# Scaling gathered rows in place, and splitting three tiles in one operation each, in a graph convolution kernel

## The chip, the cores and the metric

The kernel runs on one core of a Trainium2 chip. The metric is the time of one execution on the device, in microseconds. A core has five engines that work through their own instruction streams and meet at semaphores: TensorE (PE, matmuls), VectorE (DVE), ScalarE (ACT), GpSimd (POOL) and SyncE (SP, which only issues transfers here).

## The reference

A graph layer is followed by a mixture-of-experts FFN. The part around the change is the graph layer, over 3125 nodes of 256 features, 53125 edges sorted by destination, and 16 relations.

```
def gnn(h, weight, norm, src, dst, rel_type):
    transformed = jnp.einsum('ni,rio->rno', h, weight)
    msg = transformed[rel_type, src] * norm
    return jax.ops.segment_sum(msg, dst, num_segments=h.shape[0])

x = x + gnn(layernorm(x), weight, edge_weight, src, dst, edge_type)
x = x + ffn(layernorm(x)[None], ...)[0]
```

The FFN routes all tokens by one softmax over 8 experts, takes the top two, computes `gelu(x W1 + b1) W2 + b2` for each, sums them by weight, adds x and applies a layer norm with gamma and beta.

## The kernel before

The kernel sums before it transforms: for each destination node and relation it sums the normalised source rows times the edge's norm, and multiplies that sum by the relation's weights afterwards. Edges go in 416 tiles of 128. Three tiles are a group, and there are 139 groups (`NGR`), the loop from about 35 to 595 us. After the loop come the rest of the transforms and the FFN.

In the loop, for each group `gr`:

- **GpSimd** gathers the three source rows per partition by indirect transfers into `gath` (L421), a ring of 12 tiles. It waits until the low parts of group `gr - 4` are made.
- **ScalarE** runs `split_hi(gr)` (L553): it multiplies each gathered tile by its column of norms and rounds it to fp32r into `hi` (L558, 256 columns, one operation per tile). Then it runs `evacuate(gr - 1)` (L561): it waits for `carried`, and copies the finished sums of the group before from PSUM into `ring` (L571). Where the window crosses the end of the ring there are two copies, L570 and L571, by the table `CROSSES`; it marks 31 groups. Some groups also have `root` (L575) and `keep` (L581), small steps of a finished token tile.
- **VectorE** runs `choose(gr)` (L818: a 0/1 matrix `sel` by comparison), three times `split_lo` (L824: gathered row times norm, minus `hi`, as `lo`), and `carry(gr - 1)` (L834: adds the node that the last group left open into the new sums; it waits for `summed` of group `gr - 1` and for `evacuated` of group `gr - 2`). For each of the 25 token tiles, the steps of a layer norm stand between these: `add_messages` (L840), `spread` (L845), `moments` (L850), `half_variance`, `invert` (L858), `refine`, `refined`, `normalise` (L874), each in a fixed group after the tile is transformed.
- **TensorE** runs `sum_group(gr)` (L1162: for each tile `hi` and `lo`, two halves each, against `sel`, into one of two pairs of PSUM banks) and then up to six units of `transform` (L1179), whose number per group is the table `PLAN`. It is 6 in most groups from group 8 on. The trace counts two matmuls for one unit.

The order on each engine is the order of the code. What crosses from one engine to another goes by counting semaphores: `gathered`, `hi_ready`, `lo_ready`, `sel_ready`, `summed`, `carried`, `evacuated`. In `carry`, the register that addresses the ring is loaded before the waits (L830), as in `evacuate` (L564).

Of the kernel before, what the change touches and what calls it, by code (L numbers as in the profile page):

```python
# [5 lines left out]
F32 = mybir.dt.float32  # L6
# [3 lines left out]
ALU = mybir.AluOpType  # L10
ACT = mybir.ActivationFunctionType
# [21 lines left out]
GT = 3  # L33
NGR = -(-N_TILES // GT)
# [72 lines left out]
def gnn_ffn(nc, x_in, src_in, dst_in, rel_in, norm_in, w_in, wr_in, br_in, w1_in, b1_in, w2_in, b2_in,  # L107
# [6 lines left out]
    with ctx:  # L114
# [8 lines left out]
        def at(name, shape, dtype, offset):  # L123
            return nc.alloc_sbuf_tensor_at(name, shape, dtype, offset=offset)
# [4 lines left out]
        def sem(name):  # L129
            return ctx.enter_context(nc.semaphore(name))  # L130
# [58 lines left out]
        norm_flat = norm_col[:].rearrange("p c j -> p (c j)")  # L189
# [35 lines left out]
        g = at("g", [P, 2, 2, TG], F32, r_agg + 49152)  # L225
# [17 lines left out]
        gath = at("gath", [P, 4 * GT, D], F32, r_edge)  # L243
        hi = at("hi", [P, 2 * GT, D], F32R, r_edge + 12288)
        lo = at("lo", [P, 2 * GT, D], F32R, r_edge + 18432)
# [21 lines left out]
            sem("dst_ready"), sem("w0_ps"), sem("flag_cols"), sem("flag_ps"), sem("places_ready"),  # L267
            sem("keys_ready"), sem("flag_ready"))
        gathered = [sem(f"gathered{k}") for k in range(4 * GT)]
        hi_ready, lo_ready, sel_ready = sem("hi_ready"), sem("lo_ready"), sem("sel_ready")  # L270
        summed, carried, evacuated, crossed = sem("summed"), sem("carried"), sem("evacuated"), sem("crossed")
        transformed = sem("transformed")
        x1_ready, stat2_ready, mv2_ready, root_ready, rec_ready, m_ready, y_ready = (
# [29 lines left out]

        def tiles_of(g):
            return range(GT * g, min(GT * g + GT, N_TILES))

        def sums(g):
            return ps[:, 2 * (g % 2):2 * (g % 2) + 2, :]
# [6 lines left out]
        def nop_waits(engine):  # L315
            engine.nop(nofuse=True)
# [64 lines left out]
        def _(pool):  # L381
# [32 lines left out]
            pool.wait_ge(idx_ready_sem, 1)  # L414
            for gr in range(NGR):
                if gr >= 4:
                    pool.wait_ge(lo_ready, GT * (gr - 4) + GT)
                nop_waits(pool)
                for j in tiles_of(gr):
                    slot = j % (4 * GT)  # L420
                    nc.gpsimd.indirect_dma_start(  # L421
                        out=gath[:, slot, :], out_offset=None, in_=xn_d,
                        in_offset=bass.IndirectOffsetOnAxis(ap=idx_flat[:, j:j + 1], axis=0)
                    ).then_inc(gathered[slot], 16)
# [3 lines left out]
            with pool.If(general):  # L428
# [6 lines left out]
                with pool.Fori(0, NT) as t:  # L435
                    with pool.Fori(0, NCH) as c:
# [6 lines left out]
                        for k in range(CT):  # L443
                            nc.gpsimd.indirect_dma_start(
                                out=fb_gath[:, k, :], out_offset=None, in_=xn_d,
# [64 lines left out]
        def _(act):  # L510
# [42 lines left out]
            def split_hi(gr):  # L553
                if gr >= 2:
                    act.wait_ge(summed, gr - 1)
                for j in tiles_of(gr):
                    act.wait_ge(gathered[j % (4 * GT)], 16 * (j // (4 * GT)) + 16)
                    nc.scalar.activation(hi[:, j % (2 * GT), :], gath[:, j % (4 * GT), :], ACT.Copy,  # L558
                                         scale=norm_flat[:, j:j + 1]).then_inc(hi_ready, 1)

            def evacuate(gr):  # L561
                n = GN_LAST if gr == NGR - 1 else GN
# [47 lines left out]
            with act.If(general):  # L610
                with act.Fori(0, NT) as t:
                    with act.Fori(0, NCH) as c:
                        for k in range(CT):
# [4 lines left out]
                                                 scale=norm_col[:, bass.ds(c, 1), k]).then_inc(fb_split_hi, 1)  # L618
# [69 lines left out]
        def _(dve):  # L688
# [3 lines left out]
            V = nc.vector  # L692
# [20 lines left out]
            def biases(b):  # L713
# [32 lines left out]
                                   in1=rel_col[:].rearrange("p c j -> p (c j)"), op0=ALU.mult, op1=ALU.add  # L746
# [5 lines left out]
            for i in range(GT):  # L752
                n = len(range(i, N_TILES, GT))
                V.scalar_tensor_tensor(out=win_flat[:, i:N_TILES:GT], in0=key_flat[:, i:N_TILES:GT],
                                       scalar=float(-N_RELS * PLACE[i]), in1=w0[:, 0:n], op0=ALU.add,
                                       op1=ALU.subtract).then_inc(keys_ready, 1)
            dve.wait_ge(keys_ready, GT)

            def places():
                p0, wraps, pl = fl_row[:, 0, 0:NGR], fl_row[:, 1, 0:NGR], fl_row[:, 2, 0:NGR]  # L760
                after(V.tensor_scalar(p0, w0[0:1, :], 1.0 / N_RELS, float(N_NODES - 1), ALU.mult, ALU.min))
                after(V.tensor_scalar(wraps, p0, float(RN), None, ALU.is_ge))
                for m in range(2, -(-N_NODES // RN)):
                    after(V.scalar_tensor_tensor(out=wraps, in0=p0, scalar=float(RN * m), in1=wraps, op0=ALU.is_ge,
                                                 op1=ALU.add))
                after(V.scalar_tensor_tensor(out=pl, in0=wraps, scalar=float(-RN), in1=p0, op0=ALU.mult, op1=ALU.add))
                V.tensor_copy(place0[:], pl).then_inc(dve_meta, 1)
                V.tensor_scalar(place1[:], pl, float(FRONT - RN), float(FRONT - GN), ALU.add, ALU.max).then_inc(dve_meta, 1)
                meta[0] += 2
                dve.wait_ge(dve_meta, meta[0])  # L770
                dve.sem_inc(places_ready, 1)
# [42 lines left out]
            def choose(gr):  # L814
                n = len(tiles_of(gr))
                if gr >= 2:
                    dve.wait_ge(summed, gr - 1)
                V.tensor_tensor(sel[:, gr % 2, 0:n, :], iota[:].unsqueeze(1).to_broadcast([P, n, WK]),  # L818
                                win_flat[:, GT * gr:GT * gr + n].unsqueeze(2).to_broadcast([P, n, WK]), ALU.is_equal
                                ).then_inc(sel_ready, 1)  # L820

            def split_lo(j):
                dve.wait_ge(hi_ready, j + 1)
                V.scalar_tensor_tensor(out=lo[:, j % (2 * GT), :], in0=gath[:, j % (4 * GT), :],  # L824
                                       scalar=norm_flat[:, j:j + 1], in1=hi[:, j % (2 * GT), :].bitcast(F32),
                                       op0=ALU.mult, op1=ALU.subtract).then_inc(lo_ready, 1)

            def carry(gr):

# [17 lines left out]
            def moments(t):  # L847
                dve.wait_ge(stat2_ready, t + 1)
                nop_waits(dve)
                V.bn_aggr(mv2[:, t % 2, :], stat2[:, t % 2, :]).then_inc(mv2_ready, 1)  # L850
# [27 lines left out]
            for gr in range(NGR):  # L878
                choose(gr)
                if gr == 0:  # L880
                    places()
                tiles = tiles_of(gr)
                split_lo(tiles[0])
                for t in range(NT):
                    if gr == DONE_AT[t] + 3:
                        moments(t)
                    if gr == DONE_AT[t] + 4:
                        refined(t)
                split_lo(tiles[1])
                for t in range(NT):  # L890
                    if gr == DONE_AT[t] + 3:
                        half_variance(t)
                    if gr == DONE_AT[t] + 4:
                        normalise(t)
                if gr < NGR - 1:
                    split_lo(tiles[2])
                for t in range(NT):
                    if gr == DONE_AT[t] + 2:
                        add_messages(t)
                    if gr == DONE_AT[t] + 3:  # L900
                        invert(t)
                if gr > 1:
                    carry(gr - 1)
                for t in range(NT):
                    if gr == DONE_AT[t] + 2:
                        spread(t)
                    if gr == DONE_AT[t] + 3:
                        refine(t)
                if gr == 1:
                    misses()  # L910
                if gr == 4:
                    dve.wait_ge(flag_ps, 1)
                    V.tensor_scalar(flag[:, 0:1], bank[6][0:1, 64:65], 0.5, None, ALU.is_gt).then_inc(flag_ready, 1)
# [32 lines left out]
            with dve.If(general):  # L946
                dve.wait_ge(fb_const, 2)
                dve.wait_ge(fb_x, 32)
                with dve.Fori(0, NT) as t:
                    with dve.Fori(0, NCH) as c:  # L950
                        for k in range(CT):
# [6 lines left out]
                                                   in1=fb_hi[:].bitcast(F32), op0=ALU.mult, op1=ALU.subtract  # L958
# [28 lines left out]
            def token_lo(gi, b):  # L987
# [10 lines left out]
                                          in1=br[:], op0=ALU.mult, op1=ALU.add))  # L998
# [116 lines left out]
        def _(pe):  # L1115
# [34 lines left out]
            def sum_group(gr):  # L1150
                if gr >= 2:
                    pe.wait_ge(evacuated, gr - 1)
                pe.wait_ge(sel_ready, gr + 1)
                tiles = tiles_of(gr)
                for i, j in enumerate(tiles):
                    pe.wait_ge(lo_ready, j + 1)
                    first, last = i == 0, i == len(tiles) - 1
                    n = WINS[i] * N_RELS
                    cols = slice(PLACE[i] * N_RELS, PLACE[i] * N_RELS + n)
                    for part in (hi, lo):  # L1160
                        for h in range(KH):
                            done = mm(sums(gr)[:, h, cols], part[:, j % (2 * GT), h * P:(h + 1) * P],  # L1162
                                      sel[:, gr % 2, i, 0:n], start=first and part is hi, stop=last and part is lo,
                                      skip_group_check=True)
                done.then_inc(summed, 1)
# [153 lines left out]
```

## Time and profile before

| | us |
|---|---|
| median of three runs | 799.17 |
| lowest, highest | 796.98, 799.46 |
| profiled execution: time | 799.41 |
| profiled execution: span in the trace | 797.6 |

| engine | busy us | share of the span |
|---|---|---|
| TensorE matmuls | 720.7 | 90% |
| TensorE weight loads | 664.9 | 83% |
| VectorE | 511.3 | 64% |
| GpSimd | 483.4 | 61% |
| ScalarE | 437.0 | 55% |

The span of the trace is a little shorter than the time of the execution, since some work lies around it. A share is an average over the whole program; how the engines stand to each other in the loop is read from the rows further below. An engine that is busy 97% of a stretch can still be followed closely by another that would become the bound with little more work.

### The profile page before, as it was taken

The numbers are of one execution on the slowest core, as the hardware profiler recorded it, in microseconds if no ns is written. First come the engines' busy times: TensorE is split into PE (matmuls) and PEld (weight loads), VectorE is DVE, ScalarE is ACT, GpSimd is POOL, SyncE is SP. The second block draws the span as 40 slices with busy tenths as digits, with TensorE's granted clock in tenths as the row PEclk, the third lists the DMA queues.
The fourth block names the chain that finished last, engine by engine and source line by source line (L and its number), as shares of the span: only waits on it lengthen the run. The fifth ranks groups of instructions, "written<-read, shape, count | busy, mean of one in ns | idle before, by whom it ended". The sixth has DMA issues, their size and how long they took to land.

```text
span 797.6 us, 14514 instructions
## 1 busy us (share of the span) xinstructions
PE 720.7 (90%) x4571; PEld 664.9 (83%) x4571; DVE 511.3 (64%) x1210; ACT 437.0 (55%) x916; POOL 483.4 (61%) x512
## 2 busy tenths in 40 slices
PE   1259999999999999999999999999999599999993
PEld 1158988998998999899899989989997499999993
DVE  6487657666775766776576576666651467767763
ACT  5346566566556656656665665665550465544550
POOL 5467777776776777677677777767700063443441
PEclk9999999999999999999999999999999799999997
DMA  8953333333333333333333333333314100000000
GB/s 263 327 152 106 103 100 100 104 102 94 104 102 92 100 104 102 93 100 103 96 100 106 98 96 105 101 93 103 103 47 173 54 2 28 13 27 26 26 13 30
DMA packets 38623, 75.64 MB, mean 95 GB/s; under 512 B 7918, under 2 KB 22782, under 8 KB 38554
## 3 DMA queue, kind: packets, MB, share of 16 engines
q0 software_dynamic: 19968, 54.55, 23.7%
q1 hardware_dynamic: 18074, 19.41, 7.4%
q10 hardware_dynamic: 512, 0.85, 0.4%
q8 instruction: 32, 0.52, 0.3%
q14 instruction: 37, 0.30, 0.1%
HBM read 68.30 MB, written 6.48 MB: 94 GB/s over the span
## 4 chain that ended last, share of the span: by engine, by line
PE 65%; DVE 10%; issue 8%; ACT 7%; ACTq 4%; DMA 3%; DVEq 1%; POOL 1%; SPq 0%; POOLq 0%
PE ps L1179 30%; PE ps L1162 16%; PE ps L1122 6%; PE ps L1123 6%; PE ps L1124 6%; DVE lo L824 6%; ACT hi L558 3%; ACTq L564 2%; ACTq L569 2%; DMA x<-in_x_dram 1%; DVE ps L834 1%; ACT xn L536 1%; ACT acc L581 1%; ACT ring L571 1%; DVEq L830 1%
## 5 line engine op out<-in xcount | busy, mean ns | idle before, releaser
L421 POOL DMA_INDIRECT gath<-xn_d,idx_col x416 | 406.1, 976 | 151.6 <-issue 110.1
L1179 PE MATMUL ps<-w,ring 128*128 128x256 f32 (+1 forms) x1600 | 369.5, 381 | 0.0
L1179 PEld LDWEIGHTS ps<-w,ring 128*128 128x128 f32 (+1 forms) x1600 | 293.2, 189 | 39.5 <-issue 0.2
L824 DVE SCALAR_TENSOR_TENSOR lo<-gath,norm_col,hi 128x256 fp32r<-128x256 f32 x416 | 184.0, 481 | 131.8 <-ACT hi L558 131.8
L1162 PE MATMUL ps<-sel,hi 128*128 128x176 f32 (+2 forms) x832 | 193.8, 315 | 38.1 <-DVE lo L824 37.9
L571 ACT ACTIVATE ring<-ps 128x896 f32 (+1 forms) x139 | 129.9, 935 | 164.4 <-DVE ps L834 164.0
L558 ACT ACTIVATE hi<-gath,norm_col 128x256 fp32r<-128x256 f32 x416 | 180.4, 501 | 14.7 <-DMA gath<-xn_d,idx_col 14.6
L1162 PEld LDWEIGHTS ps<-sel,hi 128*128 128x128 f32 x832 | 139.5, 199 | 49.2 <-issue 42.5
L1162 PE MATMUL ps<-sel,lo 128*128 128x176 f32 (+2 forms) x832 | 171.2, 288 | 0.0
L818 DVE TENSOR_TENSOR sel<-iota,ps 128x816 fp32r<-128x816 f32 (+1 forms) x139 | 138.0, 993 | 0.0
L1162 PEld LDWEIGHTS ps<-sel,lo 128*128 128x128 f32 x832 | 133.9, 199 | 0.0
L668 ACT ACTIVATE g<-ps,b1s 128x256 f32<-128x256 f32 x104 | 43.4, 468 | 63.8 <-PE ps L1124 59.4
L834 DVE TENSOR_TENSOR ps<-ps,ring 128x32 f32<-128x32 f32 x138 | 29.8, 216 | 62.1 <-PE ps L1162 45.6
L1045 DVE TENSOR_TENSOR g_lo<-g,g_hi 128x512 fp32r<-128x512 f32 x52 | 50.6, 996 | 24.4 <-ACT g_hi L674 24.4
L1122 PE MATMUL ps<-xs_hi,w_lo 128*128 128x256 f32 x208 | 60.1, 289 | 0.5 <-issue 0.5
L1123 PE MATMUL ps<-xs_lo,w_hi 128*128 128x256 f32 x208 | 59.9, 288 | 0.0
L1124 PE MATMUL ps<-xs_hi,w_hi 128*128 128x256 f32 x208 | 59.9, 288 | 0.0
L570 ACT ACTIVATE ring<-ps 128x896 f32 x31 | 28.6, 922 | 54.9 <-DVE ps L834 54.9
L1123 PE MATMUL ps<-w_lo,g_hi 128*128 128x256 f32 x200 | 56.6, 283 | 0.0
L1122 PE MATMUL ps<-w_hi,g_lo 128*128 128x256 f32 x200 | 56.6, 283 | 0.0
L1124 PE MATMUL ps<-w_hi,g_hi 128*128 128x256 f32 x200 | 56.6, 283 | 0.0
L453 POOL TENSOR_TENSOR var_eps<-mv,eps 128x2 f32<-128x2 f32 (+1 forms) x13 | 2.5, 194 | 81.3 <-DVE mv L1064 81.3
(150 smaller groups left out, 584.6 us busy)
## 6 DMA issues: line engine op xcount, KB each, us to landing
gath<-xn_d,idx_col POOLq DMA_INDIRECT x416, 2.8
w<-in_L_gnn_weight_dram SPq DMA_DIRECT2D x16, 256.0 KB, 5.9
w_all<-in_L_ffn_W_dram SPq DMA_DIRECT2D x8, 512.0 KB, 7.7
out_dram<-o SPq DMA_DIRECT2D x12, 256.0 KB, 2.1
x<-in_x_dram SPq DMA_DIRECT2D x2, 640.0 KB, 8.0
xn_d<-xn SPq DMA_DIRECT2D x2, 640.0 KB, 3.6
w_raw<-in_L_ffn_W_dram SPq DMA_DIRECT2D x2, 512.0 KB, 4.1
x<-in_x_dram SPq DMA_DIRECT2D x1, 768.0 KB, 8.2
```

The lines of the kernel that those rows point to most:

```text
L421: nc.gpsimd.indirect_dma_start(out=gath[:, slot, :], out_offset=None, in_=xn_d, in_offset=bass.IndirectOffsetOnAxis(ap=idx_flat[:, j:j + 1 ...
L558: nc.scalar.activation(hi[:, j % (2 * GT), :], gath[:, j % (4 * GT), :], ACT.Copy, scale=norm_flat[:, j:j + 1]).then_inc(hi_ready, 1)
L571: nc.scalar.activation(agg[:, :, :, bass.ds(at0, n)], window, ACT.Copy).then_inc(evacuated, 1)
L668: last = nc.scalar.activation(g[:, u % 2, v, :], bank[u][:, v * TG:(v + 1) * TG], ACT.Gelu, bias=b1s[:, q:q + 1])
L818: V.tensor_tensor(sel[:, gr % 2, 0:n, :], iota[:].unsqueeze(1).to_broadcast([P, n, WK]), win_flat[:, GT * gr:GT * gr + n].unsqueeze(2).to_ ...
L824: V.scalar_tensor_tensor(out=lo[:, j % (2 * GT), :], in0=gath[:, j % (4 * GT), :], scalar=norm_flat[:, j:j + 1], in1=hi[:, j % (2 * GT), : ...
L1045: V.tensor_tensor(g_lo[:, b, 2 * u:2 * u + 2, :], g[:, u % 2, :, :], g_hi[:, b, 2 * u:2 * u + 2, :].bitcast(F32), ALU.subtract).then_inc(g ...
L1122: mm(out_ap, a_lo, b_hi, start=first, stop=False)
L1123: mm(out_ap, a_hi, b_lo, start=False, stop=False)
L1124: return mm(out_ap, a_hi, b_hi, start=False, stop=last)
L1162: done = mm(sums(gr)[:, h, cols], part[:, j % (2 * GT), h * P:(h + 1) * P], sel[:, gr % 2, i, 0:n], start=first and part is hi, stop=last ...
L1179: done = mm(bank[4 + t % 2][0:n, 0:D], agg[:, h, r, col:col + n], w[:, r, h, :], start=k == 0, stop=k == UNITS - 1)
```

## The change

ScalarE no longer rounds tile by tile. It first multiplies the three gathered tiles by their norms in place, in `gath`, waits for its own third operation (the new semaphore `scaled`), and rounds all three tiles, 768 columns, into `hi` in one operation. VectorE makes the three low parts in one subtraction of 768 columns, without the factor, as the rows are scaled already. The semaphores `hi_ready` and `lo_ready` count groups in place of tiles, and TensorE and GpSimd wait for groups accordingly. The steps of the layer norm that stood between the three low parts now stand ahead of the one.

```diff
+        def of_group(g, groups):
+
+            at = g % groups * GT
+            return slice(at, at + len(tiles_of(g)))
...
                 if gr >= 4:
-                    pool.wait_ge(lo_ready, GT * (gr - 4) + GT)
+                    pool.wait_ge(lo_ready, gr - 3)
...
-                for j in tiles_of(gr):
+                tiles = tiles_of(gr)
+                for j in tiles:
                     act.wait_ge(gathered[j % (4 * GT)], 16 * (j // (4 * GT)) + 16)
-                    nc.scalar.activation(hi[:, j % (2 * GT), :], gath[:, j % (4 * GT), :], ACT.Copy,
-                                         scale=norm_flat[:, j:j + 1]).then_inc(hi_ready, 1)
+                    row = gath[:, j % (4 * GT), :]
+                    nc.scalar.activation(row, row, ACT.Copy, scale=norm_flat[:, j:j + 1]).then_inc(scaled, 1)
+                act.wait_ge(scaled, tiles[-1] + 1)
+                nc.scalar.activation(hi[:, of_group(gr, 2), :], gath[:, of_group(gr, 4), :], ACT.Copy
+                                     ).then_inc(hi_ready, 1)
...
-            def split_lo(j):
-                dve.wait_ge(hi_ready, j + 1)
-                V.scalar_tensor_tensor(out=lo[:, j % (2 * GT), :], in0=gath[:, j % (4 * GT), :],
-                                       scalar=norm_flat[:, j:j + 1], in1=hi[:, j % (2 * GT), :].bitcast(F32),
-                                       op0=ALU.mult, op1=ALU.subtract).then_inc(lo_ready, 1)
+            def split_lo(gr):
+                dve.wait_ge(hi_ready, gr + 1)
+                V.tensor_tensor(lo[:, of_group(gr, 2), :], gath[:, of_group(gr, 4), :],
+                                hi[:, of_group(gr, 2), :].bitcast(F32), ALU.subtract).then_inc(lo_ready, 1)
...
-                tiles = tiles_of(gr)
-                split_lo(tiles[0])
                 for t in range(NT):
                     if gr == DONE_AT[t] + 3:
                         moments(t)
                     if gr == DONE_AT[t] + 4:
                         refined(t)
-                split_lo(tiles[1])
                 for t in range(NT):
                     if gr == DONE_AT[t] + 3:
                         half_variance(t)
                     if gr == DONE_AT[t] + 4:
                         normalise(t)
-                if gr < NGR - 1:
-                    split_lo(tiles[2])
+                split_lo(gr)
...
                 pe.wait_ge(sel_ready, gr + 1)
+                pe.wait_ge(lo_ready, gr + 1)
                 tiles = tiles_of(gr)
                 for i, j in enumerate(tiles):
-                    pe.wait_ge(lo_ready, j + 1)
```

ScalarE, one group without a crossing in the middle of the loop, from its first wait for a gathered tile to the evacuation (`place_95` is the table of ring positions). Before:

```order
L558 ACTIVATE hi<-gath,norm_col 128x256 [waits gathered6,summed]
L558 ACTIVATE hi<-gath,norm_col 128x256 [waits gathered7]
L558 ACTIVATE hi<-gath,norm_col 128x256 [waits gathered8]
L564 TENSOR_LOAD place_95
L564 ISA x2
L571 ISA [waits transformed,carried]
L571 ACTIVATE ring<-ps 128x32x28
```

ScalarE in such a group with the change:

```order
L565 ACTIVATE gath<-gath,norm_col 128x256 [waits gathered0,summed]
L565 ACTIVATE gath<-gath,norm_col 128x256 [waits gathered1]
L565 ACTIVATE gath<-gath,norm_col 128x256 [waits gathered2]
L567 ACTIVATE hi<-gath 128x768 [waits scaled]
L573 TENSOR_LOAD place_95
L573 ISA x2
L580 ISA [waits transformed,carried]
L580 ACTIVATE ring<-ps 128x32x28
```

Three operations became four, and the first one that VectorE can use is the fourth. The evacuation, now L580, still waits for the carry.

VectorE in a group that has the steps `moments`, `half_variance` and `invert` of a token tile, from the window choice to the carry. Before:

```order
L818 TENSOR_TENSOR sel<-iota,ps 128x816 [waits summed]
L824 SCALAR_TENSOR_TENSOR lo<-gath,norm_col,hi 128x256 [waits hi_ready]
L850 BN_AGGR mv_78<-stat_77 128x2 [waits stat2_ready]
L824 SCALAR_TENSOR_TENSOR lo<-gath,norm_col,hi 128x256 [waits hi_ready]
L854 TENSOR_SCALAR half_ve<-mv_78 128x1 [waits mv2_ready]
L824 SCALAR_TENSOR_TENSOR lo<-gath,norm_col,hi 128x256 [waits hi_ready]
L858 RECIPROCAL rec_81<-root_80 128x1 [waits root_ready]
L830 TENSOR_LOAD place_95
L830 ISA x2
L834 ISA [waits evacuated,summed]
L834 TENSOR_TENSOR ps<-ps,ring 128x2x16
```

VectorE in that group with the change:

```order
L827 TENSOR_TENSOR sel<-iota,ps 128x816 [waits summed]
L858 BN_AGGR mv_78<-stat_77 128x2 [waits stat2_ready]
L862 TENSOR_SCALAR half_ve<-mv_78 128x1 [waits mv2_ready]
L833 TENSOR_TENSOR lo<-gath,hi 128x768 [waits hi_ready]
L866 RECIPROCAL rec_81<-root_80 128x1 [waits root_ready]
L838 TENSOR_LOAD place_95
L838 ISA x2
L842 ISA [waits evacuated,summed]
L842 TENSOR_TENSOR ps<-ps,ring 128x2x16
```

The small steps moved ahead of the only low part, and the carry still stands behind it in the order of the engine.

## Rows read from the trace of the kernel before

**Rows 1.** Busy us by engine, TensorE clock, DMA share and GB/s, 250 to 595.
```profile
250.00:595.00 345.00, 336.46 (x2037) 308.37 (x2036) 227.30 (x549) 210.16 (x444) 241.09 (x247) 1.00 0.33 96
```

**Rows 2.** Timeline of PE: start, length, engine, line, operation.
```profile
304.52 0.54 PE L1162 MATMUL ps<-sel,hi 128*128 128x176 f32 x2
...
306.10 2.75 PE L1179 MATMUL ps<-w,ring 128*128 128x256 f32 x12
308.50 0.55 PE L1162 MATMUL ps<-sel,hi 128*128 128x176 f32 x2
```

**Rows 3.** Timeline of DVE beside it.
```profile
305.74 0.48 DVE L824 SCALAR_TENSOR_TENSOR lo<-gath,norm_col,hi 128x256 fp32r<-128x256 f32 x1
306.13 0.16 DVE L858 RECIPROCAL rec<-root 128x1 f32<-128x1 f32 x1
```

**Rows 4.** Timeline of DVE, before the transforms begin; in brackets, idle and releaser.
```profile
62.09 0.22 DVE L834 TENSOR_TENSOR ps<-ps,ring 128x32 f32<-128x32 f32 x1 [0.35 <-issue]
62.22 1.00 DVE L818 TENSOR_TENSOR sel<-iota,ps 128x816 fp32r<-128x816 f32 x1
63.79 1.28 DVE L824 SCALAR_TENSOR_TENSOR lo<-gath,norm_col,hi 128x256 fp32r<-128x256 f32 x3 [0.57 <-ACT hi L558]
65.40 0.22 DVE L834 TENSOR_TENSOR ps<-ps,ring 128x32 f32<-128x32 f32 x1 [0.33 <-issue]
```

**Rows 5.** Timeline of ACT, the same stretch.
```profile
62.44 0.93 ACT L571 ACTIVATE ring<-ps 128x896 f32 x1 [1.21 <-DVE ps L834]
63.26 1.29 ACT L558 ACTIVATE hi<-gath,norm_col 128x256 fp32r<-128x256 f32 x3
```

**Rows 6.** Timeline of DVE, two carries with a ring crossing between them.
```profile
316.33 0.22 DVE L834 TENSOR_TENSOR ps<-ps,ring 128x32 f32<-128x32 f32 x1 [0.34 <-issue]
...
320.99 0.22 DVE L834 TENSOR_TENSOR ps<-ps,ring 128x32 f32<-128x32 f32 x1 [0.33 <-issue]
```

**Rows 7.** Timeline of ACT behind the second carry: crossing, tile copies, rounding.
```profile
321.88 0.92 ACT L570 ACTIVATE ring<-ps 128x896 f32 x1 [1.74 <-DVE ps L834]
322.69 0.94 ACT L571 ACTIVATE ring<-ps 128x896 f32 x1
323.51 0.28 ACT L581 ACTIVATE acc<-ps 128x128 f32<-128x128 f32 x1
...
324.01 1.32 ACT L558 ACTIVATE hi<-gath,norm_col 128x256 fp32r<-128x256 f32 x3
```

**Rows 8.** Timeline of ACT in the FFN: two operations, a wait for them, a third.
```profile
639.31 0.84 ACT L668 ACTIVATE g<-ps,b1s 128x256 f32<-128x256 f32 x2
640.18 0.63 ACT L674 ACTIVATE g_hi<-g 128x512 fp32r<-128x512 f32 x1
```

**Rows 9.** Instructions of a line: count, shortest/median/longest ns, first and last start.
```profile
L674 ACT ACTIVATE g_hi<-g x52: 629/632/635, 637.7 to 776.9; 128x512 fp32r<-128x512 f32 x52
...
L660 ACT ACTIVATE w_hi<-w_raw x2: 1043/1045/1047, 638.3 to 640.7; 128x1024 fp32r<-128x1024 f32 x2
...
L989 DVE TENSOR_TENSOR xs_lo<-acc,xs_hi x13: 678/680/693, 629.5 to 767.9; 128x512 fp32r<-128x512 f32 x13
```

**Rows 10.** Timeline of DVE in the FFN, behind the ACT operation at 640.18.
```profile
640.85 1.50 DVE L1045 TENSOR_TENSOR g_lo<-g,g_hi 128x512 fp32r<-128x512 f32 x1 [1.43 <-ACT g_hi L674]
```

**Rows 11.** Chain of work, 314 to 318: start, length, engine's queue, line.
```profile
315.86 0.19 DVEq L830
```

**Rows 12.** Timeline of DVE, a token tile's addition.
```profile
329.09 0.41 DVE L840 TENSOR_TENSOR x<-x,ps 128x256 f32<-128x256 f32 x1
```

**Rows 13.** Instructions of the line of the carry, as in rows 9.
```profile
L834 DVE TENSOR_TENSOR ps<-ps,ring x138: 195/216/227, 52.1 to 594.7; 128x32 f32<-128x32 f32 x138
```

**Rows 14.** Instructions of two lines of low parts, as in rows 9.
```profile
L824 DVE SCALAR_TENSOR_TENSOR lo<-gath,norm_col,hi x416: 451/481/550, 35.2 to 592.1; 128x256 fp32r<-128x256 f32 x139
...
L1045 DVE TENSOR_TENSOR g_lo<-g,g_hi x52: 677/783/1955, 638.7 to 778.0; 128x512 fp32r<-128x512 f32 x52
```

**Rows 15.** Timeline of PE, the first transforms.
```profile
73.79 3.79 PE L1179 MATMUL ps<-w,ring 128*128 128x256 f32 x12
```

More of the change, by code:

```diff
@@ L269, in gnn_ffn @@
         gathered = [sem(f"gathered{k}") for k in range(4 * GT)]
-        hi_ready, lo_ready, sel_ready = sem("hi_ready"), sem("lo_ready"), sem("sel_ready")
+        scaled, hi_ready, lo_ready, sel_ready = sem("scaled"), sem("hi_ready"), sem("lo_ready"), sem("sel_ready")
         summed, carried, evacuated, crossed = sem("summed"), sem("carried"), sem("evacuated"), sem("crossed")
```

## Prediction

> **What bounds the kernel now.** I read the busy shares first, by stretch: from 250 to 595 us, inside the loop over edge groups, TensorE is busy 336.5 of 345 us, 97.5%, while VectorE, ScalarE and GpSimd are at 61 to 70% [rows 1]. A group costs TensorE 3.98 us: 12 transform matmuls begin at 306.10 and a whole group of work starts every 3.98 us there (304.52 to 308.50) [rows 2]. So in the average group TensorE sets the pace, and the split work looks well hidden: the third low part for the sums that begin at 308.50 starts at 305.74 and lasts 0.48 us, ready 2.28 us early [rows 3].
>
> That cover is misleading, so I next read the early stretch, where no transforms exist yet. There the carries (VectorE, L834) begin at 62.09 and 65.40: 3.31 us apart, although TensorE has spare time [rows 4]. What turns there is a round of ScalarE and VectorE alone, closed by the program order of both engines: carry(g-1) releases evacuate(g-1); split_hi(g+1) stands behind that evacuation on ScalarE; the low parts of g+1 follow; and carry(g) stands behind these low parts on VectorE. One round is one group. From [rows 4] and [rows 5] its parts are: carry start to evacuation start 0.35 (62.09 to 62.44), to the first rounding 0.82 (63.26), to the first low part 0.53 (63.79), three low parts 1.28 (65.07), then 0.33 idle, and the next carry: 3.31.
>
> The same round shows inside the TensorE-bound part where ScalarE has more to do. In a group whose window crosses the end of the ring there are two evacuations: carries at 316.33 and 320.99, 4.66 us apart, with 0.33 us of "issue" before the second [rows 6], that is 1.35 above 3.31. The parts agree: carry to L570 0.89 in place of 0.35, and 0.81 more from L570 to L571 [rows 7]. Two accumulating copies of a token tile (L581) add 0.50, from 323.51 to 324.01 [rows 7]. So TensorE (3.98) and the round (3.31, 4.66 with a crossing) are near each other already, and what the change adds to the round decides.
>
> **The round with the change, part by part.**
> - Rounding. Before, VectorE started when the first tile was rounded, 0.53 after it began. Now three scalings in place come first. They are the same operation with the same input, scale and width, so I take the same 1.29 us for three [rows 5].
> - The new wait on `scaled`. The nearest pair is L668 x2, then a wait for its own end, then L674: 639.31 plus 0.84 is 640.15, and L674 starts at 640.18 [rows 8]. So 0.03. Bounds 0 and 0.1.
> - The new operation of 768 columns. L674 rounds 512 columns in 0.632, L660 1024 in 1.045 [rows 9]; half way is 0.84. It has no scale operand, like those two. Both ends, 0.63 and 1.05, are bounds, but the width fixes the middle to about 0.05.
> - The hop to VectorE 0.04, as from the end of L674 (640.81) to L1045 at 640.85 [rows 10].
> - The low part in one operation. A subtraction of 512 columns with both sources in SBUF, L989, takes 0.680 [rows 9]. By the sums of 816 columns against it (L818: 1.00 [rows 4], 304 columns for 0.32) 256 more columns cost 0.27, so 0.95. This saves 0.33 of the 1.28. Bounds 0.68 and 1.00.
> - Low part to carry. The 0.33 idle was a register load (L830) and what follows: the load is seen at 315.86, when the last low part, begun near 315.50, is still running, and the carry follows 0.47 after it [rows 11, 6]. Counted from the start of the operation ahead of it that is 0.36 + 0.47 = 0.83. Behind an operation of 0.95 it is hidden; I take 0, with 0.33 as the upper bound and -0.07 (the overlap of neighbours) as the lower.
>
> Sum of a plain round: 0.35 + 0.82 + 1.29 + 0.03 + 0.84 + 0.04 + 0.95 = **4.32 us**, 1.01 more than 3.31 and more than TensorE's 3.98. So the round replaces TensorE as the bound in every group. The low parts of a group come late to TensorE by then, and so does its next work: sums and transforms (3.98) fit inside a round, and TensorE waits about 0.3 us in plain groups and 1.7 in those with a crossing (4.32 + 1.35 - 3.98). One instead of three waits for low parts on TensorE costs nothing beyond this, since the round is already counted to the end of the single operation.
>
> Extra items of the round. A crossing: 1.35, 31 times (the table CROSSES in the code marks 31 of the 139 groups). A tile's two copies L581: 0.50, 22 of the 25 tiles (three come after the loop). A tile's addition L840, 0.41 [rows 12]: before it filled the 0.33 gap, now it stands between low part and carry with nothing to hide in: 0.42, 22 times. The reciprocal L858, 0.16 [rows 3], 22 times likewise. What the change moved ahead of the low part (moments, refined, half_variance, normalise: under 1 us together) lies in VectorE's wait for ScalarE, now 0.12 + 1.00 us of window choice against 3.33 us from carry to rounding's end, so 0. GpSimd's gathers wait for the low parts of four groups earlier, as before, and need under 4 us a group: 0.
>
> **The sum.** There are 138 carries, so 137 rounds, from 52.1 to 594.7: 542.6 us before [rows 13]. Now 137 x 4.32 = 591.8; 31 x 1.35 = 41.9; 22 x 0.50 = 11.0; 22 x 0.42 = 9.2; 22 x 0.16 = 3.5; together 657.4, or 4.80 a group. That is 114.8 more. What lies before 52.1 is set by the index work and what lies after 594.7 (203 us) by transforms and the FFN, none of it touched. The profiled execution took 799.41 with a span of 797.6; the median of the three is 799.17, 0.24 less. 799.4 + 114.8 = 914.2, against the median 914.
>
> **Rivals.**
> 1. *Not slower.* TensorE's queue stays the bound: the 2.28 us by which the low parts were early absorb the added 1.01, and the time stays at 799. For it speaks the 97.5%. It decides where a plain round is under 3.98, 0.34 less than my sum. Against it: the lead of 2.28 is not a store that lasts, because carry(g) stands behind low part g+1, so each round starts later than the last by 0.34, and the lead is used up in seven groups. Within it, a round between 4.0 and 4.2 would give 870 to 895.
> 2. *The 0.33 stays, or the long low part is slowed.* If the register load only starts at the end of the long operation, the round is 4.65: 45 us more, 959. About the same comes from contention: L1045, the same kind of subtraction of 512 columns, takes 0.677 to 1.955 us, median 0.783, in the FFN while GpSimd computes [rows 14]; its longest is three times its shortest; with 0.3 more per low part, a third of 0.95, the time is 914 + 41 = 955. Against it, the low parts of now keep to 0.451 to 0.550 [rows 14] though GpSimd issues gathers 70% of the time [rows 1]. The Trainium skill, "SBUF — State Buffer", section "Who interferes with whom", says that a VectorE instruction with two SBUF inputs contends only with a GpSimd instruction that reads SBUF; by that rule too the gathers would have to read enough to matter, and this trace shows no sign of it.
> 3. *The clock.* TensorE now pauses in every group. The first 12 transforms of all, begun at 73.79 after a stretch with short pauses in every group, took 3.79 us against 2.75 later [rows 15, 2]. If pauses bring the clock from 2.4 to 1.2 GHz in half of the groups, TensorE's 3.98 becomes 7.96 there, the mean group (4.80 + 7.96)/2 = 6.38, and the loop 874: 331 more, about 1131. Against it, a slow TensorE has no pauses left, so it recovers, as it did in those first transforms. The Trainium skill, "TensorE: Matmul & The Clock Gate", section "A second HAM failure mode: psum-queue depth-cycling", says that frequent micro-idles between groups of matmuls make the clock oscillate between its levels; the slow first transforms here agree that it can be low after short pauses, and no row shows it falling for them.
>
> **Numbers.** My forecast (round 4.2 to 4.45, 895 to 935): 0.74, at 914. Round 4.0 to 4.2: 0.05. Rival 1 with no change: 0.04; a gain of the 0.33 of VectorE anywhere: 0.01. Rival 2: 0.11. Rival 3: 0.05. The range takes in the forecast, the upper end of rival 2, and the nearer part of the short rounds: 888 to 960, leaving out about 1 in 8, since the price of rival 2 is a bound of an unknown. Faster by over 0.3% 0.01, within 0.3% 0.04, slower 0.95; 0.3% is about what a measurement of this kernel tells from no change.
>
> **What would show it.** In the profile after: three scalings of 0.5 each and one rounding near 0.84; a low part near 0.95 with the carry right behind it; plain carries 4.3 apart in the early and in the middle stretch alike; TensorE near 83% in the loop, waiting for the low part in nearly every group; VectorE's wait for ScalarE up; the span after the last carry still 203 us. Wrong if middle carries stay 3.98 apart (rival 1), if 0.33 "issue" remains or the low part is over 1.2 (rival 2), or if the 12 transforms take far over 2.75 (rival 3).

## The result, and the profile after

| | before | after |
|---|---|---|
| median, us | 799.28 (4 runs) | 901.19 (4 runs) |
| lowest to highest | 796.98 to 799.46 | 900.34 to 901.63 |
| span of the profiled execution | 797.6 | 898.5 |
| ratio, 95% interval | | 1.128 (1.126 to 1.130) |

The change costs 102 us. The forecast was slower by 115, at 914, with a range of 888 to 960. The time is inside it, 13 us below the forecast.

All of it lies in the loop over edge groups. The line of the carry, now L842, with the lines that feed it; columns as in [rows 9]:

```profile
L565 ACT ACTIVATE gath<-gath,norm_col x416: 489/499/526, 34.3 to 693.2; 128x256 f32<-128x256 f32 x139
...
L567 ACT ACTIVATE hi<-gath x139: 630/843/849, 37.8 to 693.8; 128x768 fp32r<-128x768 f32 x138, 128x512 fp32r<-128x512 f32 x1
...
L833 DVE TENSOR_TENSOR lo<-gath,hi x139: 693/959/975, 38.7 to 694.4; 128x768 fp32r<-128x768 f32 x138, 128x512 fp32r<-128x512 f32 x1
...
L842 DVE TENSOR_TENSOR ps<-ps,ring x138: 195/208/223, 52.1 to 696.8; 128x32 f32<-128x32 f32 x138
```

The first carry begins at 52.1 as before. The last begins at 696.8 in place of 594.7 [rows 13]: the 137 rounds take 644.7 us in place of 542.6, 102.1 more. What follows the last carry is 898.5 - 696.8 = 201.7 us, against 202.9. The three operations that the forecast priced are 0.499, 0.843 and 0.959 us long, against 0.50, 0.84 and 0.95.

The early stretch again, VectorE, ScalarE and TensorE together, one plain round; it answers to [rows 4] and [rows 5]:

```profile
64.86 0.20 DVE L842 TENSOR_TENSOR ps<-ps,ring 128x32 f32<-128x32 f32 x1
...
65.18 0.93 ACT L580 ACTIVATE ring<-ps 128x896 f32 x1 [1.24 <-DVE ps L842]
...
66.01 1.29 ACT L565 ACTIVATE gath<-gath,norm_col 128x256 f32<-128x256 f32 x3
...
67.33 0.84 ACT L567 ACTIVATE hi<-gath 128x768 fp32r<-128x768 f32 x1
...
68.20 0.97 DVE L833 TENSOR_TENSOR lo<-gath,hi 128x768 fp32r<-128x768 f32 x1 [2.24 <-ACT hi L567]
69.09 0.20 DVE L842 TENSOR_TENSOR ps<-ps,ring 128x32 f32<-128x32 f32 x1
```

The round is 69.09 - 64.86 = 4.23 us where it was 3.31. Carry to evacuation 0.32, to the scaling 0.83, three scalings 1.29, 0.03 for the wait on `scaled`, the rounding 0.84, 0.03 more to the low part at 68.20, and 0.89 from there to the next carry. The "issue" time ahead of the carry is gone. The chain of work of 64 to 66 us shows why:

```profile
63.98 0.33 DVE lo L833
64.31 0.04 issue
64.35 0.19 DVEq L838
...
64.86 0.22 DVE ps L842
```

The register step (L838) comes 0.37 us after the low part begins, while it still runs, and the carry starts 0.08 us before the low part ends. It is a near thing: from register step to carry it was 0.47 us before, where nothing else held the carry back [rows 11, 6], and it is 0.51 here. In the middle of the loop the same round holds; here it is at 338.75 to 342.99, 4.24 us, beside TensorE's transforms:

```profile
338.75 0.22 DVE L842 TENSOR_TENSOR ps<-ps,ring 128x32 f32<-128x32 f32 x1 [0.21 <-issue]
...
340.16 2.75 PE L1183 MATMUL ps<-w,ring 128*128 128x256 f32 x12
...
342.99 0.21 DVE L842 TENSOR_TENSOR ps<-ps,ring 128x32 f32<-128x32 f32 x1
```

Who waits, over the whole program (engine, line, releaser: us in total, times, longest):

```profile
DVE lo L833 <- ACT hi L567: 340.7, 138, 11.9
POOL gath L426 <- DVE lo L833: 166.7, 133, 3.7
...
PE ps L1166 <- DVE lo L833: 107.6, 74, 19.7
```

TensorE waits for low parts 107.6 us in place of 37.9, and VectorE for roundings 340.7 in place of 131.8. GpSimd's longer wait (33.8 before) is a consequence only: it is ahead of ScalarE, which waits 12.7 us for gathered rows, and 14.6 before.

The starts of the 138 carries give all 137 rounds. A round with nothing else in it takes 4.24 us, in all but a few. A crossing round is 5.57, so a crossing adds 1.33; a tile's two copies add 0.51; a tile's addition 0.33; a reciprocal 0.13.

### The profile page after: what moved, and what is told of

Its sections match the earlier page's. It is cut to its first block, busy times and chain, and to the rows that moved or that the text cites. A ratio compares the mean times of both kernels' runs of the same rounds, so it can differ in the third digit from the quotient of the medians.

```text
span 898.5 us, 14376 instructions
## 1 busy us (share of the span) xinstructions
PE 752.5 (84%) x4571; PEld 673.1 (75%) x4571; DVE 461.2 (51%) x933; ACT 553.3 (62%) x1055; POOL 472.1 (53%) x512
## 4 chain that ended last, share of the span: by engine, by line
ACT 39%; PE 21%; issue 18%; DVE 12%; DVEq 4%; ACTq 3%; DMA 2%; POOL 1%; POOLq 0%; SPq 0%
ACT gath L565 19%; ACT hi L567 13%; DVE lo L833 5%; PE ps L1126 5%; PE ps L1127 5%; PE ps L1128 5%; ACT ring L580 4%; PE ps L1183 4%; DVEq L838 3%; DVE ps L842 3%; ACTq L578 2%; ACT acc L590 1%; ACT xn L541 1%; DVE x L848 1%; DVEq L842 1%
## 5 line engine op out<-in xcount | busy, mean ns | idle before, releaser
L426 POOL DMA_INDIRECT gath<-xn_d,idx_col x416 | 394.6, 949 | 263.2 <-DVE lo L833 166.7
L1183 PE MATMUL ps<-w,ring 128*128 128x256 f32 (+1 forms) x1600 | 379.7, 388 | 0.0
L1183 PEld LDWEIGHTS ps<-w,ring 128*128 128x128 f32 (+1 forms) x1600 | 301.3, 194 | 42.4 <-issue 0.2
L833 DVE TENSOR_TENSOR lo<-gath,hi 128x768 fp32r<-128x768 f32 (+1 forms) x139 | 133.2, 958 | 340.7 <-ACT hi L567 340.7
L1166 PE MATMUL ps<-sel,hi 128*128 128x176 f32 (+2 forms) x832 | 190.1, 312 | 108.2 <-DVE lo L833 107.6
L1166 PEld LDWEIGHTS ps<-sel,hi 128*128 128x128 f32 x832 | 137.7, 203 | 140.0 <-issue 137.9
L580 ACT ACTIVATE ring<-ps 128x896 f32 (+1 forms) x139 | 130.1, 936 | 147.2 <-DVE ps L842 145.8
L565 ACT ACTIVATE gath<-gath,norm_col 128x256 f32<-128x256 f32 x416 | 179.9, 501 | 12.8 <-DMA gath<-xn_d,idx_col 12.7
L1166 PE MATMUL ps<-sel,lo 128*128 128x176 f32 (+2 forms) x832 | 175.6, 295 | 0.0
L1166 PEld LDWEIGHTS ps<-sel,lo 128*128 128x128 f32 x832 | 138.0, 205 | 0.0
L567 ACT ACTIVATE hi<-gath 128x768 fp32r<-128x768 f32 (+1 forms) x139 | 117.0, 842 | 4.4
```

Of the source, the lines that this page charges most:

```text
L426: nc.gpsimd.indirect_dma_start(out=gath[:, slot, :], out_offset=None, in_=xn_d, in_offset=bass.IndirectOffsetOnAxis(ap=idx_flat[:, j:j + 1 ...
L565: nc.scalar.activation(row, row, ACT.Copy, scale=norm_flat[:, j:j + 1]).then_inc(scaled, 1)
L567: nc.scalar.activation(hi[:, of_group(gr, 2), :], gath[:, of_group(gr, 4), :], ACT.Copy).then_inc(hi_ready, 1)
L580: nc.scalar.activation(agg[:, :, :, bass.ds(at0, n)], window, ACT.Copy).then_inc(evacuated, 1)
L833: V.tensor_tensor(lo[:, of_group(gr, 2), :], gath[:, of_group(gr, 4), :], hi[:, of_group(gr, 2), :].bitcast(F32), ALU.subtract).then_inc(l ...
L1183: done = mm(bank[4 + t % 2][0:n, 0:D], agg[:, h, r, col:col + n], w[:, r, h, :], start=k == 0, stop=k == UNITS - 1)
```

## The experiments

Times of the kernel before in the runs beside them were 799.6 to 799.9.

**1. The carry ahead of the low part, in the changed kernel.**

```diff
+                if gr > 1:
+                    carry(gr - 1)
                 split_lo(gr)
...
-                if gr > 1:
-                    carry(gr - 1)
```

> The changed kernel, with carry(gr-1) placed ahead of the low part of gr on VectorE in place of behind it. Theory (the round closed by program order): in the changed kernel carry(g) stands behind the low part of g+1, which stands behind the rounding of g+1, which stands behind evacuate(g-1), which waits for carry(g-1); a plain round is 4.24 us in its trace. With the carry ahead, that round is open, ScalarE needs 0.83 + 1.32 + 0.84 = 3.0 us a group (4.35 with a crossing) and TensorE's 3.98 sets the pace again: loop near 542 us, time 790 to 810. Rival (the added busy time of ScalarE and the single late low part cost by themselves, wherever the carry stands): the time stays within 10 us of the 901 of the changed kernel.

Measured: 814.6 us (813.3 to 817.8), 1.020 of before (1.016 to 1.023). One small operation of 0.2 us, moved across one other on the same engine, takes back 87 of the 102 us. The round is there because of the order on VectorE, not because of the engines' work. Not everywhere, though: before the transforms begin the carries are now 4.32 us apart, 0.09 more than with the carry behind, and experiment 2 shows why.

The time is 5 us above the expected range. The end of a row of four crossings shows the larger part of what is left, on ScalarE, VectorE and TensorE:

```profile
187.22 0.92 ACT L579 ACTIVATE ring<-ps 128x896 f32 x1 [0.39 <-issue]
...
191.40 0.92 ACT L579 ACTIVATE ring<-ps 128x896 f32 x1 [0.39 <-issue]
...
192.21 0.92 ACT L580 ACTIVATE ring<-ps 128x896 f32 x1
...
193.01 0.28 ACT L590 ACTIVATE acc<-ps 128x128 f32<-128x128 f32 x1
...
193.51 1.31 ACT L565 ACTIVATE gath<-gath,norm_col 128x256 f32<-128x256 f32 x3
...
193.63 1.03 PE L1183 MATMUL ps<-w,ring 128*128 128x256 f32 x4
...
194.85 0.84 ACT L567 ACTIVATE hi<-gath 128x768 fp32r<-128x768 f32 x1
195.60 0.93 ACT L580 ACTIVATE ring<-ps 128x896 f32 x1
195.73 0.96 DVE L833 TENSOR_TENSOR lo<-gath,hi 128x768 fp32r<-128x768 f32 x1 [1.57 <-ACT hi L567]
...
196.83 0.43 PE L1166 MATMUL ps<-sel,hi 128*128 128x176 f32 x2 [2.18 <-DVE lo L833]
```

Between these crossing groups ScalarE waits for no other engine, and with the added operation its list takes 4.18 us (187.22 to 191.40, 0.39 of it "issue"; the expectation had 4.35), more than TensorE's 3.98. Over four crossings in a row its lead is used up. The group behind them has 4 matmuls of transforms in place of 12, and there TensorE waits 2.18 us. Beside experiment 2 the seven such groups are 15.8 us longer in all, and the rounds before the transforms about 3.

**2. The same edit in the kernel before.**

```diff
+                if gr > 1:
+                    carry(gr - 1)
                 split_lo(tiles[0])
...
-                if gr > 1:
-                    carry(gr - 1)
```

> The kernel before, with carry(gr-1) placed ahead of the three low parts of gr. Theory: the round of 3.31 us (4.66 with a crossing, 5.18 with a tile's copies) that binds in the early groups and in the crossings is opened there too; TensorE is then the only bound, and the loop loses most of the 12 us that TensorE waits in it: 785 to 795. Rival (the round never mattered before the change, TensorE alone set the 799): within 2 us of 799.

Measured: 789.0 us (788.2 to 789.4), 0.986 (0.983 to 0.989): faster than both kernels by an edit of one line's place. The round bound the kernel before as well, and it did so in the crossings. There two carries were 4.66 apart [rows 6]; here, with a crossing between them, they are 3.98 apart, TensorE's pace:

```profile
110.61 0.22 DVE L834 TENSOR_TENSOR ps<-ps,ring 128x32 f32<-128x32 f32 x1 [1.15 <-PE ps L1162]
...
114.59 0.22 DVE L834 TENSOR_TENSOR ps<-ps,ring 128x32 f32<-128x32 f32 x1 [1.14 <-PE ps L1162]
```

In the early groups the theory failed, though the total lies in its range. Before the transforms begin, VectorE and TensorE show this:

```profile
62.99 0.21 DVE L834 TENSOR_TENSOR ps<-ps,ring 128x32 f32<-128x32 f32 x1 [1.49 <-PE ps L1162]
63.12 1.27 DVE L824 SCALAR_TENSOR_TENSOR lo<-gath,norm_col,hi 128x256 fp32r<-128x256 f32 x3
...
63.74 0.70 PE L1162 MATMUL ps<-sel,hi 128*128 128x176 f32 x2 [0.90 <-DVE lo L824]
...
66.04 0.66 PE L1162 MATMUL ps<-sel,lo 128*128 128x272 f32 x2
...
66.84 0.21 DVE L834 TENSOR_TENSOR ps<-ps,ring 128x32 f32<-128x32 f32 x1 [1.54 <-PE ps L1162]
```

The carries are 3.85 us apart, where they were 3.31. The exchange opens one round and closes another: a carry waits for the sums of its group, the low parts of the next group now stand behind this carry, and TensorE's next sums wait for those low parts. Where TensorE has transforms to do behind its sums this round is covered; here it has none. The first transform begins at 78.33 in place of 73.79 [rows 15], so that 4.5 us are lost before it and some 15 gained behind it.

**3. Only the waiting for the whole group, in the kernel before.**

```diff
             def split_lo(j):
-                dve.wait_ge(hi_ready, j + 1)
+                dve.wait_ge(hi_ready, min(j // GT * GT + GT, N_TILES))
```

> The kernel before, with the same operations, but each low part waits until all three tiles of the group are rounded. It is the batching of the change alone: nothing is added to any engine. Theory: the first low part starts 1.29 + 0.04 after the first rounding in place of 0.53, so a plain round is 3.31 + 0.80 = 4.11, over TensorE's 3.98, and the small steps between the low parts (about 0.7 us a token tile) come onto the round. Loop 137 x 4.11 + 31 x 1.33 + 22 x 1.2 = 631, time 880 to 895. Rival (the 2.28 us by which low parts are early absorb 0.80): 799 to 803. Rival (only the added ScalarE operation costs): 799.

Measured: 844.5 us (843.5 to 845.3), 1.056 (1.053 to 1.059). Both rivals at 799 are out. But my own number missed by 36 us at the least. The timeline of the early stretch shows a round of 3.67:

```profile
63.40 0.21 DVE L834 TENSOR_TENSOR ps<-ps,ring 128x32 f32<-128x32 f32 x1
...
64.56 1.29 ACT L558 ACTIVATE hi<-gath,norm_col 128x256 fp32r<-128x256 f32 x3
...
65.87 1.28 DVE L824 SCALAR_TENSOR_TENSOR lo<-gath,norm_col,hi 128x256 fp32r<-128x256 f32 x3 [1.36 <-ACT hi L558]
...
67.07 0.21 DVE L834 TENSOR_TENSOR ps<-ps,ring 128x32 f32<-128x32 f32 x1
```

The later start came as expected (1.31 in place of 0.53), but the carry follows 1.20 us after the first low part's start, where it was 1.28 + 0.33. The chain of the same round says that the register step passed ahead of the low parts:

```profile
65.87 0.32 DVE lo L824
66.19 0.03 issue
66.22 0.19 DVEq L830
...
66.67 0.48 DVE lo L824
```

The three low parts now wait for one thing. Once it is there they are all handed on, and the register step starts 0.35 after the first of them, not after the last. So the 0.33 of the kernel before belonged to the wait ahead of the third low part, not to the carry. I had used this very mechanism in the forecast and overlooked it here.

A plain round of 3.67 is still under TensorE's 3.98, so most of the 45 us must lie elsewhere, and it does: 7 of them are in the 54 rounds with nothing else in them, 38 in the others. A crossing round goes from 4.67 to 5.04. A round with `moments`, `half_variance` and `invert` takes 4.25: these steps stand among the low parts and ahead of the carry, and lie on the round now, and "issue" is back before its carry:

```profile
307.66 0.22 DVE L834 TENSOR_TENSOR ps<-ps,ring 128x32 f32<-128x32 f32 x1 [0.29 <-issue]
```

**4. The changed kernel without its scalings.**

```diff
                 for j in tiles:
                     act.wait_ge(gathered[j % (4 * GT)], 16 * (j // (4 * GT)) + 16)
-                    row = gath[:, j % (4 * GT), :]
-                    nc.scalar.activation(row, row, ACT.Copy, scale=norm_flat[:, j:j + 1]).then_inc(scaled, 1)
-                act.wait_ge(scaled, tiles[-1] + 1)
```

> The changed kernel without the three scalings: the norms are left out of the computation, all else stays. Theory: the plain round falls by 1.32 us to 2.92 and is under TensorE's 3.98 everywhere but in the crossings (4.25): TensorE bounds again, time 790 to 802, so that only about 100 of the 137 x 1.32 = 181 us taken away come back. Rival (each us of ScalarE in the loop is paid for in full): 720.

Measured: 803.1 us (799.6 to 807.3), 1.005 (1.002 to 1.007), 1 us above the range. Of the 181 us of ScalarE work that left the rounds 98 came back. In the middle of the loop most plain rounds are 3.98 to 3.99, TensorE's pace; crossing rounds are 4.23 to 4.28.

**5. The changed kernel with two of three scalings.**

```diff
-                    nc.scalar.activation(row, row, ACT.Copy, scale=norm_flat[:, j:j + 1]).then_inc(scaled, 1)
-                act.wait_ge(scaled, tiles[-1] + 1)
+                    if j < tiles[0] + GT - 1:
+                        nc.scalar.activation(row, row, ACT.Copy, scale=norm_flat[:, j:j + 1]).then_inc(scaled, 1)
+                act.wait_ge(scaled, (GT - 1) * (gr + 1))
```

> The changed kernel with two of a group's three scalings (the third tile's norms are left out of the computation). Theory: a plain round falls by one scaling, 0.43 us by the starts of neighbours, from 4.24 to 3.81; with the items of the token tiles a stretch without crossings still averages 3.99, just TensorE's 3.98, and crossings are far above it, so nearly all of 137 x 0.43 = 59 us comes back: 840 to 852. Together with no_scaling (803, where 181 us were taken away and 98 came back) this gives the bend at the round of about 3.98. Rival (cost in proportion: 98 us for three scalings, 33 for one): 868.

Measured: 856.0 us (855.2 to 856.6), 1.071 (1.067 to 1.076), 4 above the range and 12 below the proportional rival. The round of the early stretch is 3.89, not 3.81: two scalings take 0.90 and the rounding begins 0.09 after them, where the wait on `scaled` took 0.03 behind three.

```profile
64.80 0.21 DVE L843 TENSOR_TENSOR ps<-ps,ring 128x32 f32<-128x32 f32 x1
...
65.95 0.90 ACT L566 ACTIVATE gath<-gath,norm_col 128x256 f32<-128x256 f32 x2
66.94 0.84 ACT L568 ACTIVATE hi<-gath 128x768 fp32r<-128x768 f32 x1
...
68.69 0.21 DVE L843 TENSOR_TENSOR ps<-ps,ring 128x32 f32<-128x32 f32 x1
```

137 rounds shorter by 0.35 are 48 us, and 901.2 - 48 = 853. So the first scaling taken away is worth 45 us and the other two 53 together. These points fit a bend where the round passes TensorE's pace; they do not fix its place more closely.

**6. Three subtractions in place of one.**

```diff
-                V.tensor_tensor(lo[:, of_group(gr, 2), :], gath[:, of_group(gr, 4), :],
-                                hi[:, of_group(gr, 2), :].bitcast(F32), ALU.subtract).then_inc(lo_ready, 1)
+                for j in tiles_of(gr):
+                    last = V.tensor_tensor(lo[:, j % (2 * GT), :], gath[:, j % (4 * GT), :],
+                                           hi[:, j % (2 * GT), :].bitcast(F32), ALU.subtract)
+                last.then_inc(lo_ready, 1)
```

> The changed kernel with VectorE's low parts made by three subtractions of 256 columns behind one wait, in place of one of 768. Theory: three cost 1.11 us to the end of the last (0.35 from start to start, 0.41 for one) against 0.96, and the register load ahead of the carry runs ahead since the three are dispatched together, so the round grows by 0.1 to 0.15: 915 to 922. That is what the one operation of 768 columns is worth. Rival (the 0.33 us before the carry belongs to short operations as such): the round grows by 0.45, 960.

Measured: 917.6 us (917.1 to 917.9), 1.149 (1.143 to 1.154) of before and 16.4 us over the changed kernel. The three take 1.10 where the one takes 0.96:

```profile
65.58 1.10 DVE L834 TENSOR_TENSOR lo<-gath,hi 128x256 fp32r<-128x256 f32 x3 [2.20 <-ACT hi L567]
66.60 0.21 DVE L844 TENSOR_TENSOR ps<-ps,ring 128x32 f32<-128x32 f32 x1
```

That is 0.12 us a round, and it is what the single operation is worth; the rival at 960 is out. The cheaper low part is what helps in this change: 1.28 us before, 1.10 without the factor, 0.96 in one operation.

**7. Both edits in the kernel before: carry ahead, and waiting for the whole group.**

```diff
-                dve.wait_ge(hi_ready, j + 1)
+                dve.wait_ge(hi_ready, min(j // GT * GT + GT, N_TILES))
...
+                if gr > 1:
+                    carry(gr - 1)
                 split_lo(tiles[0])
...
-                if gr > 1:
-                    carry(gr - 1)
```

> The kernel before with both edits: the carry ahead of the low parts, and each low part waiting for all three roundings. With the carry behind, that wait cost 45 us (844.5 against 799.6). Theory: with the round opened the wait lies beside TensorE's work, as ScalarE's list stays at 2.15 us a group (3.5 with a crossing), under 3.98: 788 to 793. What carry_first_after (814.6) has more than carry_first_before (789.0) is then the added rounding on ScalarE, which passes TensorE's pace in the crossings (4.35), not the batching. Rival (batching costs by itself, whatever the order): 815 to 835.

Measured: 791.8 us (789.8 to 793.1), 0.989 (0.986 to 0.992). The wait that cost 45 us with the carry behind costs 2.8 with the carry ahead, with ranges that hardly part. So waiting for the whole group costs much only inside the round. With the carry ahead, the rest of the change makes the difference between 791.8 and the 814.6 of experiment 1: 22.8 us with the added operation on ScalarE.

Put together, a plain round of the early stretch grows 3.31 -> 3.67 by waiting for the whole group (the first low part starts 1.31 after the first rounding in place of 0.53, and the carry 1.20 after it in place of 1.61), and 3.67 -> 4.24 by the added operation (0.87 with its waits, less 0.32 by the cheaper low part). In us of the whole kernel: 45 and 57. The parting is not clean, as the small steps that lie on the round in experiment 3 stand ahead of the low part in the changed kernel.

## Why the forecast was right, and where it was off

- *TensorE sets the pace, but a round of ScalarE and VectorE follows closely*: shown. Opening this round made the kernel before faster by 10.6 us and the changed kernel by 86.6 (experiments 1, 2), and lengthening it without any work added made it slower by 45 (3).
- *The round becomes the bound in every group*: shown by the rounds of 4.24 in both the early and the middle stretch, and by experiments 4 and 5. TensorE waits for low parts 74 times, not in nearly every group as I wrote: behind the crossings it was still at its transforms, late from a pause before. The sums that begin at 224.36, for one, begin 2.2 us after the end of their low part. I had also put its busy share in the loop near 83%; from 250 to 700 us, with some time behind the loop in it, it reads 394.7 of 450, 88%. The matmuls of the loop did not keep their busy time: it is 568.7 us (35 to 697) against 535.9 (35 to 595), part of it at the lower clock.
- *The sum of a plain round, 4.32*: 0.08 too long, which is 11 of the 13 us. The step that missed is the last one, "low part to carry". I took 0 with -0.07 as the lower bound; measured, the carry starts 0.88 or 0.89 after the start of a low part that lasts 0.96, so it is the lower bound that holds. The rest is 0.02 or 0.03 less between carry and evacuation.
- *Hiding the register load under the long low part*: shown by L838 at 0.37 after its start. Experiment 3 sharpened it: with operations of the same 0.48 us ahead of it, the load was exposed where the last of them had a wait of its own and hidden where the three had one wait together.
- *The new operation, the wait on `scaled`, the hop, the single low part*: 0.84, 0.03, 0.03 or 0.04 and 0.96 against 0.84, 0.03, 0.04 and 0.95. The Trainium skill, "VectorE: DVE Perf Modes", in its section on the TRN2 errata, gives (N + 151)/0.96 ns for an fp32 `tensor_tensor` addition of N columns. Taken for this subtraction that is an estimate of 0.957 us for 768 columns; the measured median, 0.959, agrees.
- *The extra items*: crossing 1.33 against 1.35, copies 0.51 against 0.50, addition 0.33 against 0.42, reciprocal 0.13 against 0.16. By these and 4.24 a loop is 137 x 4.24 + 31 x 1.33 + 22 x 0.97 = 643.5; the trace has 644.7. The addition is short by 0.09, near the overlap of 0.08 that the carry has, and the reciprocal by 0.03.
- *Rival 1* (no change) did not happen. *Rival 2* (0.33 stays, or the low part is slowed) did not either: "issue" stands before only 7 of the 138 carries, 2.1 us in all, and the low parts lie between 0.693 for the short one and 0.975 us, with GpSimd's gathers beside them.
- *Rival 3* (the clock) happened in small. Busy us of PE, PEld, DVE, ACT and POOL in stretches of 4 us, then the clock granted:

```profile
212.00:216.00 4.00, 2.19 (x16) 1.74 (x14) 0.57 (x1) 3.65 (x10) 2.83 (x3) 1.00 0.24 68
216.00:220.00 4.00, 2.24 (x10) 2.27 (x11) 2.08 (x3) 2.43 (x5) 1.33 (x2) 0.58 0.12 35
220.00:224.00 4.00, 4.00 (x14) 3.35 (x13) 2.77 (x6) 2.40 (x5) 2.45 (x3) 0.57 0.34 102
224.00:228.00 4.00, 4.00 (x26) 3.69 (x25) 2.39 (x7) 2.77 (x7) 2.38 (x3) 1.00 0.35 98
```

At the end of the four crossings TensorE had paused 3.57 us, and what came next ran at the lower level:

```profile
211.69 0.43 PE L1166 MATMUL ps<-sel,hi 128*128 128x176 f32 x2 [1.34 <-DVE lo L833]
...
217.76 0.70 PE L1166 MATMUL ps<-sel,hi 128*128 128x176 f32 x2 [3.57 <-DVE lo L833]
```

The first pair, after a pause of 1.34, takes 0.43; the second 0.70. That is 1.2 in place of 2.4 GHz until 224, by when TensorE had been busy without a pause. The price was small because the round and not TensorE set the time there: ten rounds exceed the sum of their items, by 4.4 us together, and the 2.1 us of "issue" before carries lie in such rounds. The Trainium skill, "TensorE: Matmul & The Clock Gate", section "A second HAM failure mode: psum-queue depth-cycling", says that frequent short idle times between groups of matmuls make the clock go back and forth between its levels. This is borne out only in part: between 84 us and the end of the loop the clock fell nine times, every time in or just behind a row of crossings: eight times at a pause of 2.9 to 3.6 us and once behind one of 1.71. The shorter pauses of plain rounds brought none. The length of a pause does not decide it alone: the kernel before had one of 2.68 us without a fall (it ended at 121.49) and one of 1.66 with a fall (at 528.19).

What stays open: what, beside the length of a pause, decides whether the clock falls; and why no_scaling is 1 us above its range, with executions between 799.6 and 807.3. Its trace shows ScalarE waiting 39.4 us for gathered rows, where the changed kernel has 12.7; I did not test that.

## What to carry to other kernels

In a loop over in-order engines, look for the round that program order closes: an operation that stands behind one which, through other engines, waits for the same operation of the turn before. Its length is a second bound beside the busiest engine, and it can be read where that engine happens to have little to do. An early result in such a round is not slack, and the cheapest cure may be to exchange two neighbours on one engine: here that gave back 87 of 102 us, and 10.6 in a kernel whose loop kept TensorE busy for 97.5% of its time. Look then for the round that the exchange closes: here it was longer than the one it opened (3.85 against 3.31, 4.32 against 4.23) wherever TensorE had no transforms to cover it, and only the gain of the later groups paid for that.

## What was not expected of the hardware

- Whether a register load was exposed depended here on the semaphore wait of the operation ahead of it. Ahead of a carry behind three separately waiting low parts it cost 0.33 us; behind three that waited once it cost nothing, and the chain shows it at 0.35 us after the first of them began.
- Neighbours overlap on VectorE even with a semaphore wait between them, if it is already met: a carry starts 0.07 to 0.08 us before the operation ahead of it ends.
- The granted clock of a stretch read high before its first change. From 60 to 72 us, before any transform, the same matmuls take 0.70 and 0.63 us in the changed kernel and in the one of experiment 1, but the clock reads 1.00 in the one and 0.50 in the other:

```profile
60.00:72.00 12.00, 8.60 (x36) 7.99 (x36) 5.76 (x10) 8.48 (x15) 8.01 (x9) 1.00 0.34 97
```

```profile
60.00:72.00 12.00, 8.14 (x38) 7.44 (x38) 6.02 (x10) 8.72 (x15) 7.64 (x9) 0.50 0.32 89
```

The first is the changed kernel, the second that of experiment 1. The lengths of like matmuls tell the clock there, and the column does not.
